# Gated cross-attention and FFN: second tile's row maxima written in place by ScalarE, first q chunk spread by 128-row selections

## The edit

Tile 1's row maxima take tile 0's way: eight `mrow` matmuls with one column each put them on rows 32 and 96 of `tpb`, and two ScalarE copies write them into row 32 of `q_m`. The eight `put` DMAs, their semaphores and the buffer `nm` are gone. Chunk 0 of q is spread with `sel_wide`, selections over all 128 rows, padded with zeros by GpSimd, into the banks of `mxb`, where before it used four 32-row strips and the banks `quad` that hold k's spread. The counts of k's and q's evictions are kept apart. ScalarE scales the masks instead of GpSimd. All five orders are laid anew.

```diff
 SP_ORDER = order("""
-    x wk c*2 wq cols sel masks wq wv wo slab*2 units kput mput*2 rows qput*2 slab*2 put slab put slab put slab
-    put slab*5 y*4
+    x wk c*2 wq cols sel masks wq wv wo slab*2 units kput mput*2 rows qput*2 slab*10 y*4
 """)
 PE_ORDER = order("""
-    warm*18 xT warm*8 xT warm*2 k q*2 spk q*2 warm spq warm*4 spq mxh*2 q*2 mxh*2 q mxh q spq mxh*2 mrow v mxh
-    spq mxh v mxh mrow mxh sc mxh sc mxh*2 mrow sc mxh sc mxh wt*2 mxg mrow wt*2 sc mxg sc denT mxg wt sc mrow
-    mxg sc wt mxg wt*2 mrow mxg sc denT sc mxg wt mrow wt attT mxg sc*2 attT sc out mrow out wt*2 sc*2 wt sc x2T
-    wt*3 denT gu attT gu denT out attT gu out gu*2 down x2T gu*7 down*5
+    warm*21 xT warm*8 xT k warm*2 q*2 spk q spq q mxh*2 q spq mxh q mxh q mxh q spq mxh*2 mrow v mxh spq mxh v
+    mxh*2 mrow sc mxh sc mxh mrow mxh wt mxh wt mxh sc mxg mrow sc wt mxg sc wt mxg mrow sc wt mxg denT wt sc mxg
+    attT sc wt mxg mrow wt sc*2 mxg mrow sc mxg wt*3 sc denT out attT sc wt mrow out sc*2 denT wt*2 sc attT wt
+    x2T wt out gu denT gu attT gu out gu*2 down x2T gu*7 down*5
 """)
...
-    power1*2 mask_q wql*2 wvl wo cast wo cast xb cast*5 power2 cast*5 power2 ya*2
+    power1*2 sel_wide mask_q wql*2 wvl cast*2 wo*2 xb cast*10 power2*2 ya*2
...
-                if name == "put":
-                    sp.wait_ge(nm_done, CHUNKS + n + 1)
-                    if n == 0:
-                        sp.wait_ge(q_put, 32)
-                    for b in range(2):
-                        sp.dma_start(q_m[MAX_ROW:MAX_ROW + 1, n, b, :, :], nm[4 * b:4 * b + 4, n, :]).then_inc(rows_put[n], 16)
...
+                if name == "sel_wide":
+
+                    pool.memset(sel_wide[:, :, :, :], 0.0).then_inc(sel_zero, 1)
+                    pool.wait_ge(sel_zero, 1)
+                    pool.wait_ge(ld_sel, 16)
+                    for r in range(4):
+                        strip = slice(32 * r, 32 * r + 32)
+                        last = pool.tensor_copy(sel_wide[strip, r, :, :], sel[strip, 2, :, :])
+                    last.then_inc(sel_wide_ready, 1)
...
                     t, m = divmod(n, CHUNKS)
                     act.wait_ge(mrow_ready, n + 1)
-                    if t == 0:
-                        for b in range(2):
-                            row = 64 * b + MAX_ROW
-                            last = act.activation(qs[row:row + 1, 0, 4 * m:4 * m + 4, :].rearrange("p i q -> p (i q)"), tpb[row:row + 1, :],
-                                                  ACT.Copy)
-                        last.then_inc(nm_done, 1)
-                    else:
-                        act.activation(nm[:, m, :], tpb[0:8, 0:P], ACT.Copy).then_inc(nm_done, 1)
+                    if n == CHUNKS:
+                        act.wait_ge(q_put, 32)
+                    for b in range(2):
+                        row = 64 * b + MAX_ROW
+                        to = q_m[MAX_ROW:MAX_ROW + 1, m, b, :, :] if t else qs[row:row + 1, 0, 4 * m:4 * m + 4, :]
+                        last = act.activation(to.rearrange("p i q -> p (i q)"), tpb[row:row + 1, :], ACT.Copy)
+                    last.then_inc(nm_done, 1)
...
                 if name == "spq":
                     pe.wait_ge(q_low, n + 1)
-                    pe.wait_ge(spread_done, 2 * (n + 1))
+                    if n == 0:
+
+                        pe.wait_ge(sel_wide_ready, 1)
+                    elif n == 1:
+                        pe.wait_ge(ks_done, 2)
+                    else:
+                        pe.wait_ge(spread_done, n)
+                    for r in range(4):
+                        for part, half in enumerate((qh, ql)):
+                            if n == 0:
+                                last = mm(mxb[:, r // 2, L * (r % 2):L * (r % 2 + 1)], sel_wide[:, r, part, :], half[:, n, :],
+                                          start=part == 0, stop=part == 1)
...
                     if g % 2 == 0:
-                        if t == 0:
-                            pe.wait_ge(nm_done, g // 2 + 1)
-                        else:
-                            pe.wait_ge(rows_put[g // 2], 32)
+                        pe.wait_ge(nm_done, n // 2 + 1)
```

More of the change, by code:

```diff
@@ L65 @@
-    wt*3 denT gu attT gu denT out attT gu out gu*2 down x2T gu*7 down*5
+    warm*21 xT warm*8 xT k warm*2 q*2 spk q spq q mxh*2 q spq mxh q mxh q mxh q spq mxh*2 mrow v mxh spq mxh v
+    mxh*2 mrow sc mxh sc mxh mrow mxh wt mxh wt mxh sc mxg mrow sc wt mxg sc wt mxg mrow sc wt mxg denT wt sc mxg
+    attT sc wt mxg mrow wt sc*2 mxg mrow sc mxg wt*3 sc denT out attT sc wt mrow out sc*2 denT wt*2 sc attT wt
+    x2T wt out gu denT gu attT gu out gu*2 down x2T gu*7 down*5
 """)
 ACT_ORDER = order("""
-    ld_ident warm wk ch xh ch wq xh wq gates kh pad_m mask_k qh spk wq qh wq spq_lo wv spq wo qh wo qh spq nm spq
@@ L69 @@
-    nm exp*2 nm exp*2 nm un exp*3 nm exp un nm exp*2 nm ath exp ath exp*2 nm un exp*3 h2h un th ath th fh ath fh
-    th fh th*2 fh*2 h2h th*2 fh th fh th fh th fh th fh th fh*2
+    ld_ident warm wk ch xh ch wq xh wq kh gates mask_s pad_m qh wq spk wv spq_lo qh wq mask_k wo spq qh wo qh spq
+    nm spq nm exp*2 nm exp nm exp*2 un nm exp*2 ath exp nm exp*2 un exp nm exp ath exp nm un exp*3 ath h2h un th
+    fh ath th*2 fh*2 th*2 fh*2 h2h th*2 fh th fh th fh th fh th fh th fh*2
 """)
 DVE_ORDER = order("""
-    stats1*2 ln1 wk cl ln1 xl cl wq columns xl wq gates kl mask_m spk ql*2 spq_hi mx*4 ql mx ql mx*4 v mx*11 atT
@@ L74 @@
-    mx*8 atT mx*2 atl mx*2 atl x2 stats2 ln2 h2l atT ga atl ff atT ga ff fl atl fl ga ff x2 fl stats2 ga ff ln2
-    ga fl ff fl h2l ga ff ga fl ff ga fl ff ga fl ff ga fl ff ga fl ff ga fl ff fl y*4
+    stats1*2 ln1 wk cl ln1 cl xl columns wq xl kl wq ql spk spq_hi ql mx*3 mask_m mx ql mx ql mx*4 v mx*7 gates
+    mx*8 atT mx*2 atl mx*6 atT atl x2 stats2 atT ln2 atl h2l atT ga ff fl atl ga ff ga fl ff x2 fl stats2 ga ff
+    ln2 ga ff fl*2 h2l ga ff ga ff fl ga ff fl ga ff fl ga ff fl ga ff fl ga ff fl*2 y*4
@@ L137, in xattn_ffn @@
         ident, ident_b = sb("ident", [P, P], f32), sb("ident_b", [P, P], bf16)
-        sel = sb("sel", [P, 3, 2, P], f16)
+        sel, sel_wide = sb("sel", [P, 3, 2, P], f16), sb("sel_wide", [P, 4, 2, P], f16)
         cols, rows = sb("cols", [P, COLS], f32), sb("rows", [P, 2, D], f32)
@@ L162, in xattn_ffn @@
         mn, junk = sb("mn", [P, TT, CHUNKS, 8], f16), sb("junk", [P, 2, 2, L], bf16)
-        nm = sb("nm", [8, CHUNKS, P], f16)
         un, rden, att = sb("un", [P, 2, D], f32), sb("rden", [P, 2, 16], f32), sb("att", [P, 2, 2 * P], f32)
@@ L203, in xattn_ffn @@
         padc_ready, mask_k_ready, ident_ready = sem("padc_ready"), sem("mask_k_ready"), sem("ident_ready")
+        sel_zero, sel_wide_ready = sem("sel_zero"), sem("sel_wide_ready")
         pad_m_ready, mask_m_ready = sem("pad_m_ready"), sem("mask_m_ready")
@@ L214, in xattn_ffn @@
         v_ready, v_done = sem("v_ready"), sem("v_done")
-        spread_ready, spread_done = sem("spread_ready"), sem("spread_done")
+        spread_ready, ks_done, q0_done, spread_done = (
+            sem(n) for n in ("spread_ready", "ks_done", "q0_done", "spread_done"))
         m_ready, m_free, mrow_ready = sem("m_ready"), sem("m_free"), sem("mrow_ready")
-        nm_done, rows_put = sem("nm_done"), [sem(f"rows_put{i}") for i in range(CHUNKS)]
+        nm_done = sem("nm_done")
         t_ready, exp_done, w_ready, un_done = sem("t_ready"), sem("exp_done"), sem("w_ready"), sem("un_done")
@@ L300, in _ @@
                 if name == "kput":
-                    sp.wait_ge(spread_done, 2)
+                    sp.wait_ge(ks_done, 2)
                     sp.dma_start(k_m[low_rows, :, :, :].rearrange("p b g l -> p b (g l)"),
@@ L305, in _ @@
                 if name == "qput":
-                    sp.wait_ge(spread_done, 2 * (CHUNKS + 1))
+                    sp.wait_ge(q0_done, 1)
+                    sp.wait_ge(spread_done, CHUNKS)
                     sp.dma_start(q_m[low_rows, :, n, :, :].rearrange("p m i q -> p m (i q)"),
@@ L350, in _ @@
                 if name == "mask_q":
-                    pool.wait_ge(ld_masks, 16)
-                    pool.tensor_scalar(mask_s[:, :, :].rearrange("p i l -> p (i l)"), masks_u8[:, 0:3 * L], -BIG, 1.0,
-                                       ALU.mult, ALU.mult).then_inc(mask_sum, 1)
                     pool.wait_ge(mask_sum, 1)
-                    for t in range(TT):
-                        pool.tensor_tensor(mask_q[:, t, :], mask_s[:, t, :], mask_s[:, TT, :],
-                                           ALU.add).then_inc(mask_q_ready, 1)
+                    pool.tensor_tensor(mask_q[:, :, :], mask_s[:, 0:TT, :], mask_s[:, TT:TT + 1, :].broadcast_to([P, TT, L]),
+                                       ALU.add).then_inc(mask_q_ready, 1)
                     pool.wait_ge(ld_ident, 16)
                     pool.tensor_copy(ident_b[:, :], ident[:, :]).then_inc(ident_ready, 1)
+                if name == "sel_wide":
[6 more added lines that the diff above has]
```

(41 more changed lines are left out.)

## The program it belongs to

```python
def xattn(X, enc, causal_mask, padding_mask, ...):      # 8 kv groups, 4 query heads each, head size 16
    q = X @ Wq.T + bq;  k = enc @ Wk.T + bk;  v = enc @ Wv.T + bv
    scores = einsum('bgrqd,bgkd->bgrqk', q, k) / sqrt(16)
    scores = where(causal_mask | padding_mask, -inf, scores)
    w = softmax(scores, axis=-1)
    return einsum('bgrqk,bgkd->bgrqd', w, v) @ Wo.T + bo
def ffn(x, ...):                                        # fp8 weights, F = 1536
    return (silu(x @ gate_w * gate_scale) * (x @ up_w * up_scale)) @ down_w * down_scale
x = x + tanh(g_xattn[0]) * xattn(layernorm(x), ctx, ...)
x = x + tanh(g_ffn[0]) * ffn(layernorm(x), ...)
```

## Where the time went without the edit

| what | value |
|---|---|
| time, median of 2 runs | 105.12 us (103.8 to 106.45) |
| the profiled execution's own time | 103.53 us |
| span of its slowest core | 101.5 us (all cores 98.2 to 101.5) |
| PE busy | 91.6 us (90%) |
| DVE busy | 67.3 us (66%) |
| ACT busy | 54.4 us (54%) |
| POOL busy | 41.4 us (41%) |
| chain that ended last, by engine | PE 62%, DVE 17%, DMA 9%, ACT 5%, issue 4% |

### Its profile

One profiled execution on the slowest core, in us unless ns is written; L12 is line 12 of the kernel. 1 busy time (PEld: TensorE's weight loads), 2 busy tenths in 40 slices (PEclk: granted clock), 3 DMA queues, 4 the chain that ended last, 5 costly groups with the idle time before them and its releaser, 6 DMA issues.

```text
span 101.5 us, 2869 instructions; the slowest of 8 cores (98.2 to 101.5 us)
## 1 busy us (share of the span) xinstructions
PE 91.6 (90%) x1153; PEld 62.4 (61%) x1153; DVE 67.3 (66%) x236; ACT 54.4 (54%) x103; POOL 41.4 (41%) x44
## 2 busy tenths in 40 slices
PE   4994999999999999999579997799999999999970
PEld 1333676456544744565335686777968899976850
DVE  0049998599988679789804533379998756758331
ACT  5014879996789894746761973053424345362000
POOL 4005076999997295541455205547430000000500
PEclk9999999999999999999999999999999999999999
DMA  0889999999999998026970299986000000000211
GB/s 16 245 267 277 290 352 325 350 278 185 203 201 218 195 206 326 28 66 245 329 281 18 87 341 287 259 339 245 14 0 0 0 6 0 0 6 0 97 58 52
DMA packets 6076, 16.98 MB, mean 167 GB/s; under 512 B 624, under 2 KB 3184, under 8 KB 5872
## 3 DMA queue, kind: packets, MB, share of 16 engines
q1 hardware_dynamic: 5920, 16.74, 57.1%
q10 hardware_dynamic: 144, 0.07, 0.4%
HBM read 14.70 MB, written 0.52 MB: 150 GB/s over the span
## 4 chain that ended last, share of the span: by engine, by line
PE 62%; DVE 17%; DMA 9%; ACT 5%; issue 4%; SPq 1%
PE quad L881 8%; PE quad L865 7%; PE mxb L865 7%; DMA xin<-in_x 6%; PE avb L813 6%; DVE f_hl L632 4%; PE quad L779 4%; PE mxb L732 4%; DMA q_m<-nm 3%; PE tpb L693 3%; PE mxb L838 3%; PE quad L786 3%; PE quad L796 2%; PE mxb L740 2%; PE mxb L664 2%
## 5 line engine op out<-in xcount | busy, mean ns | idle before, releaser
L571 DVE CUSTOM_DVE_ANT_0 junk<-mxb,mask_q 128x256 bf16<-128x256 f32 x64 | 23.4, 420 | 4.6 <-PE mxb L740 2.5
L467 ACT ACTIVATE ws<-quad 128x1024 f32<-128x1024 f32 x16 | 16.1, 1024 | 3.9 <-PE quad L786 1.8
L664 PE MATMUL mxb<-warm_pe 128*128 128x512 bf16 x33 | 10.4, 468 | 1.3 <-POOL warm_pe L331 1.3
L881 PE MATMUL quad<-wd,f_hl 128*128 128x256 fp8e4 (+1 forms) x72 | 10.7, 308 | 0.0
L491 ACT ACTIVATE th<-mxb,tanh_s 128x128 f32<-128x128 f32 x16 | 5.0, 363 | 9.5 <-PE mxb L865 9.5
L813 PE MATMUL avb<-ws,va 128*32 128x128 f32 x256 | 9.2, 276 | 0.1
L865 PE MATMUL mxb<-h_l,wg 128*128 128x128 f16 x64 | 8.0, 219 | 1.4 <-issue 1.4
L881 PEld LDWEIGHTS quad<-wd,f_hl 128*128 128x128 f16 x72 | 7.0, 98 | 3.1
L632 DVE TENSOR_TENSOR f_hl<-ff,f_hl 128x256 f16<-128x256 f32 x12 | 8.1, 679 | 1.0 <-ACT f_hl L497 1.0
L391 POOL TENSOR_TENSOR xin<-xin,xb 128x256 f32<-128x256 f32 x2 | 1.4, 722 | 17.9 <-DVE xin L642 17.9
L865 PE MATMUL mxb<-h_h,wg 128*128 128x128 f16 x64 | 8.1, 219 | 0.0
(11 more groups left out here) (151 smaller groups left out, 217.9 us busy)
## 6 DMA issues: line engine op xcount, KB each, us to landing
st_f<-in_gate_w SPq DMA_DIRECT2D x3, 768.0 KB, 11.1
st_f<-in_up_w SPq DMA_DIRECT2D x3, 768.0 KB, 12.8
st_f<-in_down_w SPq DMA_DIRECT2D x2, 768.0 KB, 10.1
st_wq<-in_Wq_t SPq DMA_DIRECT2D x2, 512.0 KB, 8.7
st_wo<-in_Wo_t SPq DMA_DIRECT2D x1, 1024.0 KB, 11.3
st_wq<-in_gate_w SPq DMA_DIRECT2D x1, 768.0 KB, 4.7
st_wo<-in_up_w SPq DMA_DIRECT2D x1, 768.0 KB, 5.4
st_wq<-in_down_w SPq DMA_DIRECT2D x1, 768.0 KB, 12.9
```

The lines of the kernel that those rows point to most:

```text
L467: act.activation(ws[:, n % WS, :, :, :].rearrange("p b j q -> p b (j q)"), quad[:, score_banks(n), :], ACT.Exp, scale=1.0 / SSC).then_inc( ...
L571: last = dve.tensor_tensor_reduce(junk[:, n % 2, i, :], mxb[:, b, L * i:L * (i + 1)], mask_q[:, t, :], -1.0 / SM, 3.4e38, ALU.add, ALU.min ...
L664: mm(mxb[:, 0, :], warm_pe[:, 0:P], warm_pe[:, :], start=True, stop=True)
L881: last = mm(bank, d[:, c, tile(t)], wd8[:, c, part], start=c == 0 and s == 0, stop=c == FT - 1 and s == 1)
```

## Forecast, written ahead of the run

The prediction took TensorE to bound the kernel, busy 91.6 of 101.5 us. Gains of 1.0 (start), 1.0 (middle) and 0.3 us (earlier slabs) summed to 2.3 us, giving 102.8 us, range 101.0 to 104.9 us.

## On the chip

The kernel now needs 5.2% more time.

The kernel with the change takes 109.36 us (median of 11 runs, 108.91 to 110.31) against 105.33 us for the kernel before beside it. The ratio is 1.0515 with a 95% interval of 1.0454 to 1.0576, so it is slower by 5.2%. Some executions of every kernel here are some per cent longer, with a lower clock on one or more cores, and the ratios leave them out while the medians keep them, so a ratio can differ from the quotient of two medians. The forecast was 102.8 us.

A forecast was written before the change was run, and what follows sets the result against it.

The forecast's parts named there:

- three gains: Start of the kernel 1.0 us, middle 1.0 us net, and earlier slabs 0.3 us: 2.3 us in all.
- unchanged TensorE work: End of the FFN: claimed to stay as it was, with no gain or loss counted.
- earlier slabs: Between 58 and 64 us: slabs no longer queued behind rows win back 0.3 us of TensorE's 1.3 us loss.
- The start: Before the first maxima matmul: q's spread precedes k's eviction, q's matmuls replace warm-up; 1.0 us gain after 0.45 us extra selections.
- The middle: Second-tile rows: TensorE's 1.55 us DMA wait goes, less added copies and row matmuls, net 1.0 us; earlier slabs add 0.3 us.
- the forecast 1.3 us: Removing the row DMAs: 1.0 us net from the middle's wait plus 0.3 us from earlier slabs.
- the rival which the prediction named: Middle: ScalarE's 3.7 us extra copies delay exponentials and eat the DMA-wait gain; about 104.8 us; chance of within 2%: 0.40.

## Afterwards

### Why the prediction was wrong

**The main cause.** The change's new order for GpSimd puts the power operation of the second layernorm's first tile (it turns the variance into the reciprocal of its root, 0.55 us of work on one column) behind all twelve casts of weight slabs from float32 to fp8; before, it stood behind seven. GpSimd works its list in order, so the operation ran at 64.06 us, 4.6 us after its input was there: a cast was running, two more of 1.47 us stood in front of it, and these two had to wait 0.8 us in all for their slabs. VectorE's normalisation, TensorE's transposes, the rest of the attention's output and the FFN all hang on it. TensorE stood still 4.06 us on the slowest core, and right after that its clock was granted at about half for 6 to 7 us. With that one operation moved ahead of the last three casts, and nothing else changed, the kernel took 105.29 us in place of 109.36, which is 1.0029 of the kernel before (0.9938 to 1.0121): the whole loss, to within that interval. The same move made in the kernel before, the other way, took it from 105.68 to 120.69 us (one run).

The Trainium skill, on its page "TensorE: Matmul & The Clock Gate" in the section "Architectural detail: the array is 16× 32×32, not 1× 128×128", says that each core of GpSimd works its queue strictly first in, first out. The traces agree: the operation never overtook a cast that was waiting for its slab, in any of the runs (64.06 us in the kernel with the change, 62.69, 68.31 and 73.94 us in three others, each time right behind a cast).

**The step that failed.** The prediction summed three gains at the start and in the middle of the kernel and put the end at nothing, as "unchanged TensorE work". In fact TensorE stood still 4.06 us there and then ran at half clock. The prediction says nothing of GpSimd's new order: it counted earlier slabs as a gain of 0.3 us and did not ask what now stands behind the slabs. The diff shows it in one line (`cast*5 power2 cast*5 power2` became `cast*10 power2*2`), and the trace of before gave the price: the last cast ended at 74.0 us and the operation was wanted at 56.7 us. After the change the last cast ended some 10 us earlier, but not 17 us earlier.

**The clock.** On the slowest core the granted clock was 1.00 while TensorE stood still, then 0.58, 0.50, 0.50 and 0.71 in the four stretches of 2 us from 64 us on. Over all twelve profiled executions of the kernel with the change, the cores with a mean clock of 0.995 or more had spans of 102.4 us on average (11 cores), those near 0.98 had 105.2 us (39) and those near 0.97 had 106.6 us (46). Filling the wait with 18 warm-up matmuls left the power operation late and kept the clock at 1.00 behind it; the fastest of its four runs took 106.22 us, with a mean core span of 103.6 us against 105.6 us for the kernel with the change and 100.5 us with the operation moved. So the clock has 2 us or somewhat more of the loss and the wait 3 us or somewhat less: the fill ended on average 0.8 us after the input was there. This rests on a single run.

The Trainium skill describes this on the same page in the section "HAM oscillation — how this bites in real kernels": in a kernel whose matmuls wait for DMA in each loop, a long enough wait throttles TensorE, and the work behind it starts cold. The trace agrees, with 0.43 us between the output projection's matmuls behind the wait and 0.22 us elsewhere.

**The start: 1.0 us forecast, and it came there.** On average over the eight cores of one profile each, VectorE's first maxima reduction started at 19.9 us before the change and at 18.7 us after it (14.1 and 12.8 us after x had landed); with the power operation ahead it was 18.7 us, with the rows by DMA again 18.9 us. The eight wide selections cost what was estimated, 0.11 us apart.

The path was only in part the one named. The prediction had the spread of q's first chunk wait for k's eviction of 1.11 us on ScalarE, through the shared banks. In the trace of before, VectorE's half of that eviction took longer, 1.27 us to 17.10 us, and the low part of q (`ql`, 17.02 us, 0.47 us long), which stood behind it in VectorE's list, was what released the spread last, at 17.55 us. After the change `ql` also runs ahead of that eviction, so the new order of VectorE has a share in the gain. How much of it reached the end is unclear: the kernel with this part of the change, with rows by DMA as before and no wait at the power operation, took 104.48 us, 0.9939 of the kernel before (0.9895 to 0.9983), or 0.6 us, and its mean core span was the same as that of the kernel before (100.6 us in both). Where the gain of the start went was not found.

**The middle: 1.0 us and 0.3 us forecast, not seen.** The DMA wait of 1.55 us did go, but it was the longest of the eight cores; they had 0.6 to 1.5 us, 0.9 us on average, so less was to be won than the slowest core shows. But with the rows written directly, the first copy of the second tile has to wait for the DMA that fills `q_m`, because it now writes into it itself. On the slowest core of the kernel with the change that DMA landed at 40.2 us, behind the slabs; ScalarE stood 2.21 us for it and TensorE 2.12 us. On most other cores it was much less, and 0.3 us of TensorE on average in the kernel with the power operation ahead. ScalarE's copies cost 3.7 us more, as forecast.

With the power operation out of the way, the kernel with direct rows took 105.29 us (10 runs, median; ratio to the kernel before 1.0029) and the one with rows by DMA 104.48 us (0.9939). The difference of the ratios, 0.9%, is within their joint uncertainty of 1.0%, and the mean core spans are 100.5 and 100.6 us. So the forecast 1.3 us is not there, and a small gain or loss can't be told from none. With rows by DMA TensorE waited 1.5 us for them; with direct rows it waited about 1.5 us in all for the held copies, for the exponentials and for the second layernorm, and spent 0.7 us more on row matmuls. That fits the rival which the prediction named, in which ScalarE's extra copies eat the gain, and explains why the repaired kernel is only level with the kernel before. It does not explain the 5.2%. How much the copies did, and how much the wait for q's DMA, was not separated.

### What to carry to other kernels

When a change lays the orders of the engines anew, look on every engine for a short operation that others wait for and that now stands behind work fed by DMA, and read from the trace when the last piece in front of it can end; the short one's busy time tells nothing of its price. An order is tuned for one arrival time of its data: behind nine casts the operation was harmless with early slabs, and with late ones, when the rows went by DMA again, it cost 8.0 us over the place behind seven (112.49 us at the fastest, against 104.48 us). When a DMA is replaced by a copy of an engine, ask what the copy must now wait for that the DMA queue waited for alone.

### What the runs showed of the hardware

In the kernel with the change the clock fell late: on its slowest core it was still granted at 1.00 in the 2 us in which TensorE did nothing, and the half clock came with the work behind the wait and stayed for 6 to 7 us of nearly full load; on another of its cores, which waited 4.1 us, it was 0.87 in that stretch already. The length of the wait alone did not decide. In the profiled run of that kernel a core that waited 3.3 us had a mean clock of 0.996 and a span of 102.1 us, and one that waited 3.1 us had 0.983 and 104.4 us. In the run with the 18 warm-up matmuls in the later wait, one core stood still only 2.5 us up to 42 us, for a copy held by q's DMA, and then ran at 0.68, 0.50, 0.50 and 0.61 for four stretches of 2 us. In a kernel on eight cores whose time is that of the slowest one, this spreads the cores (102.1 to 108.0 us after, 98.2 to 101.5 us before) and so costs more than a core loses on average. When the wait was longer, the clock fell while TensorE still stood still: with the rows by DMA and the power operation behind nine casts, in a wait of 8.0 us, to 0.86 and then 0.50.
